# Interleaved class columns, scores ahead of the second projection, and split casts in a dilated-attention block

## The chip, the cores and the metric

The kernel runs on one core of one Trainium2 chip. A core has five engines that run their own instruction queues and meet at semaphores: TensorE (PE for matmuls, PEld for its weight loads), VectorE (DVE), ScalarE (ACT), GpSimd (POOL) and SyncE (SP, which here only issues DMAs). TensorE reads SBUF and writes PSUM. The metric is the device time of one execution in microseconds. Before the change three runs gave 694.15, 696.83 and 699.61 us; the median is 696.83 us.

## The reference, cut to what matters

For 8 batches of 512 tokens of width 128, the block computes `x + LN(attention(LN(x)))` and then adds `LN(FFN(LN(.)))`. The attention has 16 heads of width 64 and this mask:

```python
local = seg[None, :] == seg[:, None]          # same segment of 64 tokens
diff = jnp.abs(pos[None, :] - pos[:, None])
dil = (diff > 0) & (diff % 4 == 0) & (diff <= 4 * 64)
allowed = local | dil
```

The FFN is one 128x128 matrix (a base weight plus a small low-rank product) with a bias. A query thus sees its own segment (64 keys, "local") and the tokens of its own residue modulo 4 (its "class", 128 tokens of which the mask keeps those at most 256 away).

## The kernel before, in words

**Data.** x is normalised and transposed; it is held as two float16 parts whose sum is close to float32: `xT_hi`, `xT_lo` in token order, and `xC_hi`, `xC_lo` in class order (first the tokens of residue 0, then 1, 2, 3). Instead of queries and keys the kernel uses one matrix per head: `y = g x`, with `g` the product of the head's query and key weights, also in two parts. Scores are then products of y with x. Each product of two-part numbers is three matmuls: hi times hi, lo times hi, hi times lo.

**Steps.** The program is unrolled in steps; a step handles one *group* of two heads of one batch, 8 groups to a batch, 64 groups in all. Different parts of the work on one group stand in different steps (`LAG_Y`=5, `LAG_S`=6, `LAG_SHIFT`=7, `LAG_PV`=9, `LAG_TAIL`=10), so one step holds on TensorE, in this order: the mask and the first class scores of the group of `ps`; the first projection of the next group (`project(py, 0)`, L449 to L451); the other scores (`scores_middle`, `scores_end`, L455 and L462); the second projection (`project(py, 1)`); then for older groups the products with the probabilities (`attend_class` L499, `attend_local` L515), the shift that goes into the scores (`shift_class`, `shift_local`), and the output products (L524, float32). A step is counted here from its mask matmul (L472) to the next.

**Two kinds of step are different.** Once in 8 steps a step also transposes the x of a coming batch into the bank of the first projection (L554, called a *new step* here; 7 of the 64 steps of the main part). Once in 8 a step does the FFN of an older batch there (L560, L573, a *tail step*; 6 of the 64, two more at the end). In both, the second projection goes first and `project(py, 0)` follows after that bank has been read.

**The other engines.** Of a group's scores, VectorE forms a maximum for every query: it transposes blocks of 32x32 (`turned`, L797), takes maxima in two stages (`blk_max` L802, `quad_max` L810), adds an older group's output (`add_even`, L778 to L789), and finishes the maxima in `shifts` (L818 to L834): three reductions into `neg_max`, a transpose of 32x256 into `neg_maxT`, and a minimum of the class and the local part into `shift`. SyncE copies `shift` into one row of `y_lo` (L319), through which TensorE subtracts it from the scores. After that VectorE does whatever else its step has (statistics, normalisations), and only then the next `turned`. ScalarE copies the two projections out of PSUM (`y_sb` L690), casts them to `y_hi` (L694), casts the older probabilities to `p_hi` (L699), copies `z_sb` (L705), takes the exponential (L710) and scales the odd head's output (`u_sb` L720). GpSimd forms the low parts `y_lo` (L391) and `p_lo` (L398) and adds `att_odd` (L404). Every engine works in the order in which it was written.

Of the kernel before, what the change touches and what calls it, by code (L numbers as in the profile page):

```python
# [30 lines left out]
SEG = 64  # L31
# [8 lines left out]
HG = 2  # L40
# [54 lines left out]
def dilated_attention_lora_block(nc, x, w_q, w_k, w_v, w_o, ffn_w, ffn_b, lora_down, lora_up, down_aux, up_aux, out):  # L95
# [14 lines left out]
    with ExitStack() as ctx:  # L110
# [16 lines left out]
        mask = sb("mask", [P, P], BF16)  # L127
# [49 lines left out]
        y_hi = [sb(f"y_hi{i}", [P, HG, NP, DIL, 32], F16) for i in range(4)]  # L177
        y_lo = [sb(f"y_lo{i}", [P, HG, NP, DIL, 32], F16) for i in range(4)]
# [3 lines left out]
        neg_max = sb("neg_max", [32, 2 * P])  # L182
        neg_maxT = sb("neg_maxT", [32, 2 * P])
        shift = [sb(f"shift{i}", [HG * NP, P], F16) for i in range(2)]
# [43 lines left out]
        xC_hi_ready = sem("xC_hi_ready")  # L228
        xT_hi_ready = sem("xT_hi_ready")
        xT_ready = sem("xT_ready")  # L230
# [7 lines left out]
        quad_max_ready = sem("quad_max_ready")  # L238
        neg_max_ready = sem("neg_max_ready")
        neg_maxT_ready = sem("neg_maxT_ready")  # L240
# [54 lines left out]
        def _(sp):  # L295
# [6 lines left out]
            def step(i, s):  # L302
# [12 lines left out]
                if p.valid(TOTAL):  # L315

                    wait_step(sp, shift_ready, p, 1, 1)
                    row = y_lo[p.s % 4][0:1, :, :, :, :].rearrange("o h p r x -> o (h p) (r x)")
                    sp.dma_start(row, shift[p.s % 2][:]).then_inc(shift_placed[p.s % 2], 16)  # L319
# [25 lines left out]
        def _(pool):  # L345
# [4 lines left out]
            pool.memset(neg_max[:], 0.0)  # L350
# [5 lines left out]
            own = mask[:].rearrange("k (s i) -> k s i", i=SI)  # L356
            pool.affine_select(out=own, in_=own, compare_op=ALU.is_ge, fill=0.0, base=0,
                               pattern=[[-SI, N_SEG], [0, SI]], channel_multiplier=1).then_inc(const_step, 1)
# [20 lines left out]
            def step(i, s):  # L379
# [7 lines left out]
                if p.valid(TOTAL):  # L387
# [3 lines left out]
                    pool.tensor_tensor(y_lo[p.s % 4][:].rearrange("d h p r x -> d (h p r x)"), y_sb[p.s % 2][:].rearrange("d h n -> d (h n)"),  # L391
                                       y_hi[p.s % 4][:].rearrange("d h p r x -> d (h p r x)"), ALU.subtract).then_inc(y_lo_ready, 1)
                p = Pos(i, s, LAG_SHIFT + 1)
                if p.valid(TOTAL):

                    wait_step(pool, p_hi_ready, p, 1, 1)
# [45 lines left out]
        def _(pe):  # L442
            pe.wait_ge(const_ready, 1)

            def project(p, h):

                head = h * PAIRS_W + p.g
                xh, xl = (t[p.par][:].rearrange("d r (p x) -> d p r x", x=32) for t in (xC_hi, xC_lo))
# [4 lines left out]
            def class_scores(p, xC, y, end):  # L453
                for r in range(DIL):
                    pe.matmul(score[p.s % 2][:, r * HG * P:(r + 1) * HG * P], xC[p.par][:, r, :],  # L455
                              y[p.s % 4][:, :, :, r, :].rearrange("d h p x -> d (h p) x"), start=False, stop=end and r % 2 == 1, skip_group_check=True)

            def local_scores(p, xT, y, first, end):
                to = score[p.s % 2][:, CLS:SC].rearrange("k (h p t) -> k h p t", h=HG, p=NP)
                for pr in range(NP):  # L460
                    for half in range(2):
                        last = pe.matmul(to[half * SEG:(half + 1) * SEG, :, pr, :], xT[p.par][:, (2 * pr + half) * SEG:(2 * pr + half + 1) * SEG],  # L462
                                         y[p.s % 4][:, :, pr, :, half * SI:(half + 1) * SI],
# [3 lines left out]
            def scores_begin(p):  # L467
# [27 lines left out]
            def attend_class(p, h, first):  # L495
                for n, (xv, pr) in enumerate(parts):
                    for r in range(DIL):
                        col = (r * HG + h) * P
                        last = pe.matmul(z[h][:, r, :], xv[p.par][:, r, :], pr[p.s % 4][:, col:col + P],  # L499
# [35 lines left out]
            def step(i, s):  # L535
# [26 lines left out]
                elif py.valid(TOTAL):  # L562
# [399 lines left out]
```

## Time and profile before

| | |
|---|---|
| median of three runs | 696.83 us |
| the profiled execution | 697.42 us, span of its instructions 695.7 us |
| PE / PEld / DVE / ACT / POOL busy | 616.3 / 452.3 / 567.8 / 477.2 / 503.2 us |
| granted TensorE clock, mean | 0.954 |
| first mask matmul, last one | 44.8 us, 632.4 us |

The main part lies between 44.8 and 632.4 us; before it stands the setup (weights), after it the last batch's tail. A busy PE is not yet a PE at its peak, and averages hide that one kind of step has another limit than the next; the rows below are therefore taken from single steps.

### The profile page before, as it was taken

The page shows a single profiled execution, that of the slowest core. Times are in us where ns is not written, and L with a number is a line of the kernel's source. Part 1 is how long each engine was busy: PE and PEld are TensorE (multiplying, and loading weights), DVE is VectorE, ACT ScalarE, POOL GpSimd, SP SyncE. Part 2 cuts the span into 40 slices and gives each one's busy share as a digit, 9 for nine tenths or more (in the row PEclk, how much of TensorE's full clock was granted, in tenths as well). Part 3 has the DMA queues.
Part 4 walks back from the last instruction along what each step waited for, and adds up shares of the span by engine and source line. Part 5 has one row for each costly group of instructions (what it writes and reads, how often), then busy time and mean ns, then how long its engine had stood idle before and what let it go on. Part 6 is the DMA issues. An engine that isn't in the chain of part 4 may idle for free.

```text
span 695.7 us, 21519 instructions
## 1 busy us (share of the span) xinstructions
PE 616.3 (89%) x8677; PEld 452.3 (65%) x8677; DVE 567.8 (82%) x1531; ACT 477.2 (69%) x740; POOL 503.2 (72%) x297
## 2 busy tenths in 40 slices
PE   3775999999999989998999999998999899997731
PEld 1743667777677767776777767776777677776631
DVE  1537797799989998999989998999899998899343
ACT  1044678887778877887788787887788678886520
POOL 2023677888788787887888878878788788886352
PEclk9759999999999999999999999999999999999785
DMA  5000000001001000100001100100010000000000
GB/s 159 1 0 17 2 17 3 2 18 32 3 2 33 24 11 3 32 18 17 2 2 34 32 4 2 33 21 14 2 33 18 17 3 2 18 17 3 2 31 15
DMA packets 14199, 12.14 MB, mean 17 GB/s; under 512 B 2223, under 2 KB 11668, under 8 KB 14100
## 3 DMA queue, kind: packets, MB, share of 16 engines
q1 hardware_dynamic: 13632, 10.62, 5.0%
q8 instruction: 68, 1.11, 0.7%
q14 instruction: 31, 0.25, 0.1%
q10 hardware_dynamic: 468, 0.15, 0.1%
HBM read 6.44 MB, written 2.10 MB: 12 GB/s over the span
## 4 chain that ended last, share of the span: by engine, by line
PE 51%; DVE 29%; issue 8%; ACT 8%; POOL 2%; DMA 1%; ACTq 0%; POOLq 0%; DVEq 0%
PE work L524 11%; PE score L455 7%; DVE blk_max L802 6%; DVE turned L797 6%; PE work L499 6%; PE score L462 5%; PE work L449 4%; PE work L515 4%; PE score L472 3%; PE work L451 3%; PE work L450 3%; DVE quad_max L810 2%; ACT p_hi L699 2%; DVE att L789 2%; PE work L573 2%
## 5 line engine op out<-in xcount | busy, mean ns | idle before, releaser
L398 POOL TENSOR_TENSOR p_lo<-p,p_hi 128x1536 f16<-128x1536 f32 x64 | 198.8, 3106 | 0.9 <-ACT p_hi L699 0.9
L391 POOL TENSOR_TENSOR y_lo<-y_sb,y_hi 128x1024 f16<-128x1024 f32 x64 | 136.6, 2135 | 60.8 <-ACT y_hi L694 60.7
L690 ACT ACTIVATE y_sb<-work 128x512 f32<-128x512 f32 x128 | 76.4, 597 | 91.6 <-PE work L451 88.3
L797 DVE STREAM_TRANSPOSE turned<-score 128x1536 f32<-128x1536 f32 x64 | 113.3, 1770 | 27.4 <-PE score L462 27.4
L524 PE MATMUL work<-vo,z_sb 128*128 128x128 f32 x1024 | 131.3, 281 | 3.5 <-ACT z_sb L705 3.5
L524 PEld LDWEIGHTS work<-vo,z_sb 128*128 128x128 f32 x1024 | 119.1, 191 | 10.6 <-ACT z_sb L705 5.6
L802 DVE TENSOR_REDUCE blk_max<-turned 128x48 f32<-128x1536 f32 x64 | 112.2, 1753 | 2.2
L404 POOL TENSOR_TENSOR att_odd<-att_odd,u_sb 128x512 f32<-128x512 f32 x56 | 81.6, 1457 | 29.8 <-ACT u_sb L720 29.7
L710 ACT ACTIVATE p<-score,g_max 128x1536 f32<-128x1536 f32 x64 | 98.6, 1541 | 2.5 <-PE score L462 2.4
L720 ACT ACTIVATE u_sb<-work,rden 128x128 f32<-128x128 f32 x224 | 63.8, 368 | 49.7 <-DVE rden L785 49.7
L699 ACT ACTIVATE p_hi<-p 128x1536 f16<-128x1536 f32 x64 | 94.0, 1468 | 0.0
L705 ACT ACTIVATE z_sb<-work 128x512 f32<-128x512 f32 x128 | 68.5, 583 | 10.7 <-PE work L499 6.4
L694 ACT ACTIVATE y_hi<-y_sb 128x1024 f16<-128x1024 f32 x64 | 67.6, 1057 | 2.0
L789 DVE SCALAR_TENSOR_TENSOR att<-work,rden,att 128x128 f32<-128x128 f32 x224 | 66.6, 339 | 2.0
L449 PE MATMUL work<-xC_hi,g_hi 128*128 128x512 f16 x128 | 50.8, 397 | 8.2 <-DVE xC_lo L843 5.7
L810 DVE TENSOR_REDUCE quad_max<-blk_max 32x48 f32<-32x48 f32 x256 | 49.1, 192 | 8.1
L499 PE MATMUL work<-p_hi,xv_hi 128*128 128x128 f16 x512 | 51.1, 223 | 3.4 <-POOL p_lo L398 1.9
L450 PE MATMUL work<-xC_hi,g_lo 128*128 128x512 f16 x128 | 50.0, 391 | 0.0
L451 PE MATMUL work<-xC_lo,g_hi 128*128 128x512 f16 x128 | 50.0, 391 | 0.0
L499 PE MATMUL work<-p_lo,xv_hi 128*128 128x128 f16 x512 | 50.0, 220 | 0.0
L499 PE MATMUL work<-p_hi,xv_lo 128*128 128x128 f16 x512 | 50.0, 220 | 0.0
L472 PE MATMUL score<-mask,ident_b 128*128 128x512 bf16 x128 | 39.6, 392 | 8.3 <-ACT p L710 5.0
(138 smaller groups left out, 1111.4 us busy)
## 6 DMA issues: line engine op xcount, KB each, us to landing
x_in<-_attn_hidden_states_dram SPq DMA_DIRECT2D x8, 256.0 KB, 3.0
xn<-xn SPq DMA_DIRECT2D x32, 64.0 KB, 2.3
x_res<-_attn_hidden_states_dram SPq DMA_DIRECT2D x8, 256.0 KB, 2.6
out_dram<-x_out SPq DMA_DIRECT2D x8, 256.0 KB, 2.1
y_lo<-shift SPq DMA_DIRECT2D x64, 2.0 KB
wq_sb<-in_L_attn_w_q_dram SPq DMA_DIRECT2D x1, 512.0 KB, 4.8
wk_sb<-in_L_attn_w_k_dram SPq DMA_DIRECT2D x1, 512.0 KB, 5.8
wv_sb<-in_L_attn_w_v_dram SPq DMA_DIRECT2D x1, 512.0 KB, 7.2
```

The source lines that it names most:

```text
L391: pool.tensor_tensor(y_lo[p.s % 4][:].rearrange("d h p r x -> d (h p r x)"), y_sb[p.s % 2][:].rearrange("d h n -> d (h n)"), y_hi[p.s % 4] ...
L398: pool.tensor_tensor(p_lo[p.s % 4][:], p32[p.s % 2][:], p_hi[p.s % 4][:], ALU.subtract).then_inc(p_ready, 1)
L404: pool.tensor_tensor(att_odd[p.par][:], att_odd[p.par][:], u_sb[p.s % 2][:], ALU.add).then_inc(added_odd, 1)
L449: pe.matmul(work[h][:], g_hi[:, head, :], xh, start=True, stop=False)
L499: last = pe.matmul(z[h][:, r, :], xv[p.par][:, r, :], pr[p.s % 4][:, col:col + P], start=h == first and n == 0 and r == 0, stop=h != first ...
L524: last = pe.matmul(work[h][:, r * P:(r + 1) * P], z_sb[p.s % 2][h][:, r * P:(r + 1) * P], vo[:, h * PAIRS_W + p.g, :], start=True, stop=True)
L690: act.activation(y_sb[py.s % 2][:, h, :], work[h][:], ACT.Copy).then_inc(y_copied, 1)
L699: act.activation(p_hi[ph.s % 4][:], p32[ph.s % 2][:], ACT.Copy).then_inc(p_hi_ready, 1)
L710: act.activation(p32[pm.s % 2][:], score[pm.s % 2][:], ACT.Exp, scale=exp_scale).then_inc(exp_ready, 1)
L789: last = dve.scalar_tensor_tensor(att[p.par][:, r, :], u[:, r, :], rden[0][:, r:r + 1], att[p.par][:, r, :], ALU.mult, ALU.add)
L797: dve.transpose(turned[:], score[p.s % 2][:]).then_inc(turned_ready, 1)
L802: dve.tensor_reduce(blk_max[:], turned[:].rearrange("q (b k) -> q b k", k=32), AX_X, ALU.max).then_inc(blk_max_ready, 1)
```

## The change

1. **Class columns interleaved.** The score columns of the four classes stood one class after the other. Now classes 0 and 1 (and 2 and 3) alternate within a bank in runs of 16 columns. `mask` is widened to 256 columns for it, `y_hi` and `y_lo` are stored by segment, and the class matmuls write, and `attend_class` reads, runs of 16 with a step of 32. The column sums and counts of all matmuls are unchanged.
2. **Maxima joined by reductions.** With class and local blocks now in the same order, `shifts` joins them in a reduction (`both_max` to `neg_max`, float16), and the last step is a transpose of 32x32 that yields `shift` itself.
3. **All scores in front of the second projection** on TensorE in every step; in tail steps `scores_end` now stands behind the FFN matmul.
4. **p_hi in two parts** on ScalarE: the local 512 columns between the two `y_sb` copies, the class 1024 columns where the whole cast was.
5. **xC from SBUF.** `xC_hi` and `xC_lo` are made by ScalarE from `xT_hi` and `xT_lo` in SBUF, later in the step; VectorE's `xC_lo` subtraction is gone, and the transposed x in PSUM is read only twice.

The core of the diff:

```diff
             def project(p, h):
-                xh, xl = (t[p.par][:].rearrange("d r (p x) -> d p r x", x=32) for t in (xC_hi, xC_lo))
+                xh, xl = (t[p.par][:].rearrange("d r (g i) -> d g r i", i=SI) for t in (xC_hi, xC_lo))
...
             def class_scores(p, xC, y, end):
                 for r in range(DIL):
-                    pe.matmul(score[p.s % 2][:, r * HG * P:(r + 1) * HG * P], xC[p.par][:, r, :],
-                              y[p.s % 4][:, :, :, r, :].rearrange("d h p x -> d (h p) x"), start=False, stop=end and r % 2 == 1, skip_group_check=True)
+                    half = score[p.s % 2][:, r // 2 * 512:(r // 2 + 1) * 512].rearrange("k (g r i) -> k g r i", r=2, i=SI)
+                    pe.matmul(half[:, :, r % 2, :], xC[p.par][:, r, :],
+                              y[p.s % 4][:, :, :, r, :].rearrange("d h g i -> d (h g) i"), start=False, stop=end and r % 2 == 1, skip_group_check=True)
...
+                if py.valid(TOTAL) and py.g == 0:
+                    wait_batch(pe, xC_ready, py, 2, 2)
...
                 if ps.valid(TOTAL):
                     scores_middle(ps)
-                    if new or tail:
-                        scores_end(ps)
                 if tail:
...
+                if ps.valid(TOTAL):
+                    scores_end(ps)
                 if py.valid(TOTAL):
                     bank_free(py, prev, 1)
                     project(py, 1)
-                if ps.valid(TOTAL) and not (new or tail):
-                    scores_end(ps)
                 if new:
-                    wait_batch(pe, xT_ready, p, 1, 1)
+                    wait_batch(pe, xT_lo_ready, p, 1, 1)
...
             def shifts(p):
...
+                for half in range(2):
+                    dve.tensor_reduce(both_max[:, :, half, :, 1], loc[:, half], AX_X, ALU.max)
+                for t in range(2):
+                    last = dve.tensor_reduce(both_max[:, :, :, t, 0], cls[:, :, :, t], AX_X, ALU.max)
+                last.then_inc(both_max_ready, 2)
...
+                dve.tensor_reduce(neg_max[:], both_max[:].rearrange("x c s t m -> x (c s t) m"), AX_X, ALU.max, negate=True).then_inc(neg_max_ready, 1)
...
+                dve.transpose(shift[p.s % 2][:], neg_max[:]).then_inc(shift_ready, 1)
```

**TensorE, an ordinary step, from the low part of the class scores to the second head's products** (L455 and L462 are scores, L449 to L451 a projection, L499 `attend_class`, L515 `attend_local`). Before:

```order
L455 MATMUL score<-y_hi,xC_lo 128x256 x4
L462 MATMUL score<-y_hi,xT_hi 64x2x64 x8
L449 MATMUL work<-xC_hi,g_hi 128x512 [waits u_scaled]
L450 MATMUL work<-xC_hi,g_lo 128x512
L451 MATMUL work<-xC_lo,g_hi 128x512
L462 MATMUL score<-y_hi,xT_lo 64x2x64 x8
L499 MATMUL work<-p_hi,xv_hi 128x128 [waits y_copied,xv_ready,p_ready]
```

and now:

```order
L456 MATMUL score<-y_hi,xC_lo 128x16x16 x4
L463 MATMUL score<-y_hi,xT_hi 64x2x64 x8
L463 MATMUL score<-y_hi,xT_lo 64x2x64 x8
L449 MATMUL work<-xC_hi,g_hi 128x512 [waits u_scaled]
L450 MATMUL work<-xC_hi,g_lo 128x512
L451 MATMUL work<-xC_lo,g_hi 128x512
L500 MATMUL work<-p_hi,xv_hi 128x128 [waits y_copied,xv_ready,p_ready]
```

The two groups of local scores have come together, and the second projection now stands directly in front of the products with the probabilities.

**ScalarE, a new step, from the copy of the transposed x to u_sb.** Before:

```order
L675 ACTIVATE xC_hi<-work 128x512 [waits shifted,xT_done]
L676 ACTIVATE xT_hi<-work 128x512
L690 ACTIVATE y_sb<-work 128x512 [waits y_lo_ready,y_done] x2
L694 ACTIVATE y_hi<-y_sb 128x1024 [waits shifted,y_copied]
L699 ACTIVATE p_hi<-p 128x1536 [waits z_done,exp_ready]
L705 ACTIVATE z_sb<-work 128x512 [waits u_done,z_done] x2
L710 ACTIVATE p<-score,g_max 128x1536 [waits p_ready,shifted]
L720 ACTIVATE u_sb<-work,rden 128x128 [waits added_odd,rden_ready]
```

and now:

```order
L678 ACTIVATE xT_hi<-work 128x512 [waits shifted,xT_done]
L692 ACTIVATE y_sb<-work 128x512 [waits y_lo_ready,y_done]
L697 ACTIVATE p_hi<-p 128x512 [waits z_done,exp_ready]
L692 ACTIVATE y_sb<-work 128x512 [waits y_lo_ready,y_done]
L702 ACTIVATE y_hi<-y_sb 128x1024 [waits shifted,y_copied]
L704 ACTIVATE p_hi<-p 128x1024
L708 ACTIVATE xC_hi<-xT_hi 128x512 [waits xT_hi_ready]
L714 ACTIVATE z_sb<-work 128x512 [waits u_done,z_done] x2
L719 ACTIVATE p<-score,g_max 128x1536 [waits p_ready,shifted]
L723 ACTIVATE xC_lo<-xT_lo 128x512 [waits xT_lo_ready]
L733 ACTIVATE u_sb<-work,rden 128x128 [waits added_odd,rden_ready]
```

The class copies have moved from the front of the step to behind the casts and behind the exponential, and a part of the `p_hi` cast stands between the two `y_sb` copies (in every step).

**VectorE, `shifts`.** Before:

```order
L818 TENSOR_REDUCE neg_max<-quad_max 32x4x8 [waits neg_maxT_ready,quad_max_ready]
L822 TENSOR_REDUCE neg_max<-quad_max 32x2x8 x2
L826 STREAM_TRANSPOSE neg_maxT<-neg_max 32x256 [waits shift_ready,neg_max_ready]
L834 TENSOR_TENSOR shift<-neg_maxT 8x128 [waits shift_placed1,y_lo_ready,neg_maxT_ready]
```

and now:

```order
L832 TENSOR_REDUCE both_max<-quad_max 32x8x2 [waits neg_max_ready,quad_max_ready]
L832 TENSOR_REDUCE both_max<-quad_max 32x8x2
L834 TENSOR_REDUCE both_max<-quad_max 32x16 x2
L838 TENSOR_REDUCE neg_max<-both_max 32x32 [waits shift_ready,both_max_ready]
L843 STREAM_TRANSPOSE shift<-neg_max 32x32 [waits shift_placed0,y_lo_ready,neg_max_ready]
```

The number of dependent stages has stayed at three; the tensor-tensor minimum is gone and the transpose is an eighth as wide. The DMA of `shift` on SyncE now takes 32 rows of 32 instead of 8 of 128.

## Rows read from the trace of the kernel before

**Rows 1.** Stretches: one ordinary step; sum of eight steps from 417.76. Start:end, length, busy.

```profile
428.64:437.42 8.78, 8.78 (x135) 6.49 (x133) 8.01 (x26) 7.17 (x11) 7.78 (x6) 1.00 0.01 2
...
sum 75.43, PE 72.76 PEld 53.36 DVE 69.00 ACT 58.76 POOL 62.47; mean PE 9.10 PEld 6.67 DVE 8.62 ACT 7.34 POOL 7.81
```

**Rows 2.** Timeline of TensorE, ordinary step from 455.07: start, length, operation.

```profile
456.59 0.60 PE L455 MATMUL score<-y_hi,xC_lo 128*128 128x256 f16 x4
...
457.47 0.39 PE L449 MATMUL work<-xC_hi,g_hi 128*128 128x512 f16 x1
...
458.57 0.40 PE L499 MATMUL work<-p_hi,xv_hi 128*128 128x128 f16 x4
...
459.35 0.29 PE L515 MATMUL work<-p_hi,xv_hi 64*128 64x64 f16 x8
459.47 0.28 PE L515 MATMUL work<-p_hi,xv_lo 64*128 64x64 f16 x8
```

**Rows 3.** Timeline of TensorE, new step from 472.77 (idle before, releaser in brackets).

```profile
474.80 0.66 PE L554 MATMUL work<-ident,xn 128*128 128x128 f32 x4 [0.99 <-DVE att L789]
...
475.30 0.60 PE L455 MATMUL score<-y_hi,xC_lo 128*128 128x256 f16 x4
...
476.07 0.39 PE L462 MATMUL score<-y_hi,xT_lo 128*64 128x128 f16 x8
...
476.40 0.39 PE L449 MATMUL work<-xC_hi,g_hi 128*128 128x512 f16 x1
...
478.04 0.39 PE L449 MATMUL work<-xC_hi,g_hi 128*128 128x512 f16 x1 [0.82 <-DVE xC_lo L843]
...
478.70 0.39 PE L499 MATMUL work<-p_hi,xv_hi 128*128 128x128 f16 x4
...
479.55 0.29 PE L515 MATMUL work<-p_hi,xv_hi 64*128 64x64 f16 x8
...
482.49 2.05 PE L524 MATMUL work<-vo,z_sb 128*128 128x128 f32 x16 [0.27 <-ACT z_sb L705]
```

**Rows 4.** Timeline of ScalarE in the ordinary step of rows 2.

```profile
458.33 0.60 ACT L690 ACTIVATE y_sb<-work 128x512 f32<-128x512 f32 x1 [0.94 <-PE work L451]
458.96 1.06 ACT L694 ACTIVATE y_hi<-y_sb 128x1024 f16<-128x1024 f32 x1
459.92 1.47 ACT L699 ACTIVATE p_hi<-p 128x1536 f16<-128x1536 f32 x1
461.30 1.06 ACT L705 ACTIVATE z_sb<-work 128x512 f32<-128x512 f32 x2
```

**Rows 5.** Timeline of VectorE in the ordinary step from 463.85, ahead of the new step.

```profile
464.40 0.17 DVE L785 RECIPROCAL rden<-work 128x4 f32<-128x4 f32 x1
...
468.98 1.77 DVE L797 STREAM_TRANSPOSE turned<-score 128x1536 f32<-128x1536 f32 x1
```

**Rows 6.** Groups by line and form: count, busy us, mean ns of one.

```profile
L826 DVE STREAM_TRANSPOSE neg_maxT<-neg_max 32x256 f32<-32x256 f32 x64 | 27.7, 432 | 2.2
...
L834 DVE TENSOR_TENSOR shift<-neg_maxT 8x128 f16<-8x128 f32 x64 | 23.4, 366 | 2.2
L818 DVE TENSOR_REDUCE neg_max<-quad_max 32x32 f32<-32x128 f32 x64 | 22.5, 351 | 0.1
...
L822 DVE TENSOR_REDUCE neg_max<-quad_max 32x16 f32<-32x32 f32 x128 | 17.5, 172 | 0.0
```

**Rows 7.** Timeline of the setup: first copies of the transposed x, first weight transpose.

```profile
16.76 0.60 ACT L675 ACTIVATE xC_hi<-work 128x512 f16<-128x512 f32 x1 [0.60 <-PE work L554]
...
18.49 0.68 DVE L843 TENSOR_TENSOR xC_lo<-work,xC_hi 128x512 f16<-128x512 f32 x1
...
19.32 0.45 PE L638 MATMUL score<-ident,wq_sb 128*128 128x128 f32 x1 [2.59 <-DVE xC_lo L843]
```

**Rows 8.** Timeline of TensorE, tail step from 417.76: the first output product.

```profile
426.72 2.05 PE L524 MATMUL work<-vo,z_sb 128*128 128x128 f32 x16 [0.27 <-ACT z_sb L705]
```

**Rows 9.** Waits of the whole run: who for whom, us, times, longest.

```profile
PE score L455 <- DMA y_lo<-shift: 3.2, 2, 2.7
```

More of the change, by code:

```diff
@@ L176, in dilated_attention_lora_block @@
         y_sb = [sb(f"y_sb{i}", [P, HG, 512]) for i in range(2)]
-        y_hi = [sb(f"y_hi{i}", [P, HG, NP, DIL, 32], F16) for i in range(4)]
-        y_lo = [sb(f"y_lo{i}", [P, HG, NP, DIL, 32], F16) for i in range(4)]
+        y_hi = [sb(f"y_hi{i}", [P, HG, N_SEG, DIL, SI], F16) for i in range(4)]
+        y_lo = [sb(f"y_lo{i}", [P, HG, N_SEG, DIL, SI], F16) for i in range(4)]
         turned = sb("turned", [P, SC])
@@ L181, in dilated_attention_lora_block @@
         quad_max = sb("quad_max", [32, 4, NBLK])
-        neg_max = sb("neg_max", [32, 2 * P])
-        neg_maxT = sb("neg_maxT", [32, 2 * P])
-        shift = [sb(f"shift{i}", [HG * NP, P], F16) for i in range(2)]
+        both_max = sb("both_max", [32, HG * NP, 2, DIL // 2, 2])
+        neg_max = sb("neg_max", [32, HG * NP * DIL], F16)
+        shift = [sb(f"shift{i}", [32, 32], F16) for i in range(2)]
         p32 = [sb(f"p32{i}", [P, SC]) for i in range(2)]
@@ L317, in step @@
                     wait_step(sp, shift_ready, p, 1, 1)
-                    row = y_lo[p.s % 4][0:1, :, :, :, :].rearrange("o h p r x -> o (h p) (r x)")
+                    row = y_lo[p.s % 4][0:1, :, :, :, :].rearrange("o h g (t r) i -> o (h g t) (r i)", r=2)
                     sp.dma_start(row, shift[p.s % 2][:]).then_inc(shift_placed[p.s % 2], 16)
@@ L561, in step @@
                     last.then_inc(hidT_done, 1)
-                elif py.valid(TOTAL):
+                if py.valid(TOTAL) and py.g == 0:
+                    wait_batch(pe, xC_ready, py, 2, 2)
+                if py.valid(TOTAL) and not (new or tail):
                     bank_free(py, prev, 0)
@@ L682, in step @@
                     act.activation(hidT[:], work[0][:], ACT.Copy).then_inc(hidT_ready, 1)
-                if py.valid(TOTAL):
-                    for n in range(HG):
+                for n in range(HG):
+                    if py.valid(TOTAL):
                         h = 1 - n if turned_first else n
@@ L710, in step @@
                     act.activation(p32[pm.s % 2][:], score[pm.s % 2][:], ACT.Exp, scale=exp_scale).then_inc(exp_ready, 1)
+                if p.g == G_XT and p.valid(TOTAL):
+                    wait_batch(act, xT_lo_ready, p, 1, 1)
+                    act.activation(xC_lo[p.par][:], xT_lo[p.par][:].rearrange("d (j r) -> d r j", r=DIL), ACT.Copy).then_inc(xC_ready, 1)
                 if pv.valid(TOTAL):
@@ L820, in shifts @@
[L820 to L824 removed]
+                wait_step(dve, neg_max_ready, p, 1, 0)
+                cls = quad_max[:, :, 0:CLS // 32].rearrange("x k (t c s) -> x c s t k", t=2, s=2)
@@ L833, in shifts @@
-                of_local = neg_maxT[0:rows, P:2 * P].rearrange("q (s r i) -> q r s i", r=DIL, s=2)
-                dve.tensor_tensor(shift[p.s % 2][:].rearrange("q (r s i) -> q r s i", r=DIL, s=2), of_class, of_local, ALU.min).then_inc(shift_ready, 1)
+                dve.transpose(shift[p.s % 2][:], neg_max[:]).then_inc(shift_ready, 1)
             def step(i, s):
```

79 lines of the change are left out of this document (36 added, 43 removed).

## The prediction

> **What bounds the kernel now.** I read the table of stretches first, step by step. The reader is to see in [rows 1] that an ordinary step is wall to wall TensorE: 8.78 us long, 8.78 us busy, at a granted clock of 1.00 (the 2.4 GHz level). VectorE is next, 69.00 of 75.43 us in eight steps, so whatever TensorE gains has to leave it time. Then the timelines. [Rows 2] show what an ordinary step's stretch around the second projection costs, start to start. [Rows 3] show the new step, where TensorE stands still three times: 0.99 us for VectorE's `add_even` (L789), 0.82 us for VectorE's `xC_lo`, 0.27 us for ScalarE's `z_sb`. [Rows 4] give ScalarE's chain, [rows 5] VectorE's lateness ahead of a new step, [rows 6] the pieces of `shifts`, [rows 7] the setup, [rows 8] the tail step's wait, [rows 9] the DMA of the shift.
>
> The profiled execution took 697.42 us, 0.6 us above the median of 696.83; the sum is made against it.
>
> **The change part by part.** The main part has 64 steps: 7 new, 6 tail, 3 in which the pipeline fills, the last one, and 47 ordinary ones; 14 of those stand in pairs ahead of a new step, 33 do not.
>
> *Ordinary steps.* In [rows 2] the low class scores, the first local group, the projection and the second local group take 456.59 to 458.57, 1.98 us. In the new order the two local groups adjoin, as they do today in a new step: [rows 3] from 475.30 to 476.40, 1.10 us, and a projection there takes 478.04 to 478.70, 0.66 us. Together 1.76 us, 0.22 less, because one entry to and one exit from the half-width tiles go away. Some is given back: the projection now stands directly ahead of L499, so that L515 waits for the second `y_sb` copy. A new step has just this order today: L499 to L515 takes 0.85 us in [rows 3] against 0.78 in [rows 2]. Net 0.15 us.
>
> The rest of the step has to follow. The second `y_sb` starts 0.86 us after its projection (457.47 in [rows 2], 458.33 in [rows 4]); the projection starts at 457.69 instead, so the copies and `y_hi` come 0.22 later. From start to start `p_hi` takes 1.38 us for 1536 columns and `y_hi` 0.96 for 1024 [rows 4], so 512 columns cost 0.42 and a piece of 512 by itself 0.54. The two parts are 1.50 us, 0.12 more. The first stands where ScalarE idles 0.94 us before the second `y_sb` [rows 4]; without that cover it would cost 0.54. The second takes 0.96 instead of 1.38. So `z_sb` starts 0.20 earlier, TensorE comes for it 0.15 earlier, and `p_lo` on POOL sees its input at about the old time; `y_lo`, queued ahead of it there, starts 0.22 later into slack. 33 x 0.15 = **5.0 us**. Bounds: 0 if the copy comes 0.15 later than I think, 0.22 if L515 doesn't wait.
>
> *Strips of 16.* Class scores, projections and `attend_class` now read or write runs of 16 elements. I cost that at nothing. L515 already writes runs of 16 floats to PSUM: eight of its 64-column matmuls start within 0.12 us [rows 2] (459.35 to 459.47), two at a time, which is 2.1 columns a ns for each half, as near full rate as the 512-column matmuls are. L462 already reads `y` in runs of 16. The Trainium skill, "PSUM — Partial Sum Buffer", section Specifications (TRN2), says that any non-contiguous access pattern slows matmuls significantly; these L515 rows do not bear that out for runs of 16. By it the sum would be that of the second rival.
>
> *VectorE's shifts.* Removed: 351 + 2 x 172 + 432 + 366 ns, 1.49 us [rows 6] (the 366 is a mean; several are long). Added: two local reductions of 172; two class ones and the joining one of 64 elements in, between the 172 of 32 in and the 351 of 128 in, taken at 232; a transpose whose width is an eighth of the 432 ns one, between 54 and 432, taken at 200, as most of a short instruction is fixed. Sum 1.24 us, 0.25 less; bounds 0.9 less and 0.3 more. In an ordinary step VectorE does not bind, so this counts only in the next term.
>
> *Pairs ahead of a new step.* VectorE carries normalisations there and falls behind: L785 comes 0.55 us into the step, the next `turned` 5.13 us into it [rows 5], and TensorE waits 0.99 us in the new step [rows 3]. Scores that are ready earlier bring VectorE's first half forward, and the shorter `shifts` is a gain on this path. Bounds of this gain are 0 and 0.99; I take 0.30, nearest to the 0.25 of `shifts`. With 0.15 from the first step of the pair, 0.45. The first pair has no such lateness and yields 2 x 0.15. 6 x 0.45 + 0.3 = **3.0 us**.
>
> *New steps, from the transposes to the output.* [Rows 3] have 474.80 to 482.49, 7.69 us. The wait for `xC_lo` goes: ScalarE copies once, VectorE subtracts once, and the first projection can follow the second. What is late next is ScalarE: `p_hi`'s first part now delays the second `y_sb`, and `xC_hi` stands in front of `z_sb`. The chain: 0.50 to the class scores, 1.10, 0.86 to `y_sb`, 0.60 for it, 0.54 for the part of `p_hi`, 0.63 for the other `y_sb` with `y_hi`'s start, 0.96, 0.96, 0.54 for `xC_hi` (512 columns from SBUF; 0.60 long when read from PSUM in [rows 7]), 0.63 to L524: 7.32 us, 0.37 less. 7 x 0.37 = **2.6 us**; bounds 0 and the 0.82 of the wait. `xC_lo` behind the exponential delays `u_sb` by at most 0.54; TensorE wants `xC` in the next step only.
>
> *Setup.* The weight transposes wait for the same two copies, 2.59 us [rows 7]. Without `xC_hi` (0.60) and `xC_lo` (0.68), less what they overlap: **1.1 us**, between 0 and 1.28.
>
> *Fill, tail steps, drain.* The first shift DMA keeps TensorE waiting 2.7 us [rows 9]; its scores now come a projection earlier. I take **1.0 us**, between 0 and 2.7. In tail steps L524 waits for `z_sb` [rows 8]; moving `scores_end` behind the FFN matmul covers the wait for VectorE's bias addition, but the same ScalarE chain ends last, as long as before within 0.12: 0, between 0.27 gained and 0.3 lost. The drain: 0. The shift DMA has four times as many rows; TensorE waits for it only twice in the run [rows 9], so in the steady steps it has slack, and it is issued earlier: 0.
>
> The sum: 5.0 + 3.0 + 2.6 + 1.1 + 1.0 = 12.7, and 697.4 - 12.7 = **684.7 us**.
>
> **The rivals.**
>
> *ScalarE takes it all.* If the second `y_sb`, or `z_sb` behind it, is 0.15 us later than reckoned, every ordinary step stays at 8.78 us, and new steps gain nothing since their chain is ScalarE's already. For it: `z_sb` and TensorE meet within 0.05 us in my reckoning, and new and tail steps wait for it today [rows 3, 8]. Against it: ScalarE is busy 58.76 of 75.43 us [rows 1]. Left are 6 x 0.3 + 1.1 + 1.0 = 3.9: 693.5 us.
>
> *Strips are slow: slower than before.* The matmuls that get runs of 16 stream 3 x 4 x 256 + 6 x 512 + 24 x 128 = 9216 columns in a step; at 0.66 us for three of 512 [rows 3] that is 4.0 us. A tenth more costs 0.40 us in each of 64 steps, 25 us: 710 us. It decides from 5% on (0.20 x 64 = 12.7). For it: no row has a matmul that reads and writes runs of 16 at once, with full-width tiles. Against it: L515 and L462 as above. The skill's rule named above is this rival.
>
> *VectorE is freed altogether.* If the scores that come earlier take away the 0.99 wait, 6 x 0.69 more: 680.6 us.
>
> *It doesn't do what it says:* the five small reductions may cost as much as what they replace. Then the pairs lose 6 x 0.25: 686.2 us, inside the forecast's own range.
>
> **How the numbers follow.** A measurement of this kernel can tell about 1% from no change, 7 us. Forecast, with the last case in it: 0.68, within 681 to 690; VectorE freed: 0.09; ScalarE takes it all: 0.16; strips: 0.07. The predicted time is the forecast's, 684.7. The range goes from 677 (VectorE freed, and the 0.22 us kept in ordinary steps, 3 us more) to 693, which takes in most of the ScalarE case; strips are left out. Faster by over 1% means below 689.9: nearly all of the first two, 0.75. Within 1%: the ScalarE case and the forecast's upper end, 0.18. Slower: 0.07.
>
> **What would show it.** Ordinary steps of 8.6 us, both local groups in a row, L499 to L515 0.85 us; `shifts` nearer 1.2 us than 1.5 us; new steps with no wait for `xC`, but L524 waiting for `z_sb`; L554 still waiting for L789's successor, 0.6 to 0.8 us. It is wrong if a 256-column class matmul takes more than 0.11 us from start to start, if L515 waits more than 0.2 us, or if TensorE waits for the shift DMA in steady steps.

## The result

The changed kernel takes **676.55 us** (median of six runs, 674.38 to 680.16) against 696.33 us before (694.15 to 699.61): ratio 0.9716 [0.9674, 0.9758], 19.8 us less. The forecast of 684.7 had the direction right and two thirds of the size; the time lies 0.45 us below the low end of its range, which is less than the six runs differ by.

The profiled execution took 680.16 us, the longest of the six, so the two traces differ by 17.25 us of span only. The page of after: its span, its first table, and the chain that ended last by engine.

```profile
span 678.4 us, 21653 instructions
...
PE 607.2 (90%) x8677; PEld 458.7 (68%) x8677; DVE 539.4 (80%) x1587; ACT 487.4 (72%) x812; POOL 496.0 (73%) x296
...
PE 71%; DVE 13%; issue 7%; ACT 5%; POOL 2%; DMA 1%; ACTq 0%; POOLq 0%; DVEq 0%
```

VectorE lost 28 us of busy time, ScalarE gained 10 (the second piece of `p_hi`, the copies). Stretches of after: an ordinary step, a new step, a tail step. Behind start, end and length stand the busy time of PE, PEld, DVE, ACT and POOL with their numbers of instructions, the granted clock, and the share and GB/s of the DMA engines.

```profile
441.97:450.56 8.59, 8.57 (x135) 6.55 (x133) 7.76 (x28) 7.26 (x12) 6.94 (x5) 1.00 0.10 33
385.96:396.93 10.97, 9.44 (x138) 6.84 (x137) 9.36 (x33) 8.25 (x15) 8.98 (x6) 1.00 0.01 2
405.53:416.19 10.66, 10.38 (x146) 7.87 (x145) 7.90 (x21) 7.70 (x13) 9.01 (x5) 1.00 0.01 3
```

Before, the three took 8.78 us, 11.64 and 10.88. TensorE in the ordinary step of after, to be laid beside [rows 2]:

```profile
443.49 0.60 PE L456 MATMUL score<-y_hi,xC_lo 128*128 128x256 f16 x4
444.01 0.41 PE L463 MATMUL score<-y_hi,xT_hi 128*64 128x128 f16 x8
444.26 0.39 PE L463 MATMUL score<-y_hi,xT_lo 128*64 128x128 f16 x8
444.58 0.39 PE L449 MATMUL work<-xC_hi,g_hi 128*128 128x512 f16 x1
...
445.24 0.39 PE L500 MATMUL work<-p_hi,xv_hi 128*128 128x128 f16 x4
...
446.10 0.29 PE L517 MATMUL work<-p_hi,xv_hi 64*128 64x64 f16 x8
```

The two local groups adjoin; class scores to projection's end take 443.49 to 445.24, 1.75 us against 1.98, and L500 to L517 takes 0.86. ScalarE in the same step, beside [rows 4]:

```profile
443.69 0.60 ACT L692 ACTIVATE y_sb<-work 128x512 f32<-128x512 f32 x1
444.18 0.62 ACT L697 ACTIVATE p_hi<-p 128x512 f16<-128x512 f32 x1
445.44 0.60 ACT L692 ACTIVATE y_sb<-work 128x512 f32<-128x512 f32 x1 [0.64 <-PE work L451]
446.07 1.06 ACT L702 ACTIVATE y_hi<-y_sb 128x1024 f16<-128x1024 f32 x1
447.04 1.04 ACT L704 ACTIVATE p_hi<-p 128x1024 f16<-128x1024 f32 x1
447.98 1.06 ACT L714 ACTIVATE z_sb<-work 128x512 f32<-128x512 f32 x2
448.94 1.54 ACT L719 ACTIVATE p<-score,g_max 128x1536 f32<-128x1536 f32 x1
```

From the second `y_sb` to the exponential's start it takes 3.50 us; the exponential ends at 450.48, and the next mask matmul starts at 450.56. **That is a ring:** mask matmul, second projection, `y_sb`, `y_hi`, `p_hi`, `z_sb`, exponential, and the next mask matmul, which waits for the exponential. Before, the part from the second `y_sb` to the exponential took 3.92 us (from 458.33 in [rows 4]), and the same ring was the step. The exponential of that step ran from

```profile
462.25 1.54 ACT L710 ACTIVATE p<-score,g_max 128x1536 f32<-128x1536 f32 x1
```

to 463.79, and TensorE's output products and next mask matmul stand at

```profile
461.92 2.05 PE L524 MATMUL work<-vo,z_sb 128*128 128x128 f32 x16
463.85 0.60 PE L472 MATMUL score<-mask,ident_b 128*128 128x512 bf16 x2
```

with no idle time shown, since the output products are drawn as running up to that time. The same two rows in the ordinary step of after:

```profile
448.67 2.05 PE L526 MATMUL work<-vo,z_sb 128*128 128x128 f32 x16
450.56 0.59 PE L473 MATMUL score<-mask,ident_b 128*128 128x512 bf16 x2
```

The stretch takes 1.93 us before and 1.89 now. I read these 0.04 us as the wait for the exponential, which has gone; e4, e5 and e2, which also cast `p_hi` whole, show 1.92 or 1.93 there, e1, e3 and e11, which split it, 1.89. From [rows 2], mask to projection is 2.40 us (455.07 to 457.47), and from there to the next mask matmul 6.38: 8.78 us in all. Any cut of a step adds up to it; what tests the ring is whether the 6.38 stays as it is when the 2.40 is made longer (e2 and e5). The wall-to-wall TensorE that the prediction read in [rows 1] was a tie between TensorE and this ring. That is the theory of the experiments: **an ordinary step is the longer of TensorE's work and of the ring**. Its rival is the reading with which the prediction begins: TensorE's work alone sets the step, and the split of `p_hi` is worth a few hundredths.

### The profile page after: what moved, and what is told of

Read it like the earlier page. It is cut to its first block, busy times and chain, and to the rows that moved or that the text cites. A ratio compares the mean times of both kernels' runs of the same rounds, so it can differ in the third digit from the quotient of the medians.

```text
span 678.4 us, 21653 instructions
## 1 busy us (share of the span) xinstructions
PE 607.2 (90%) x8677; PEld 458.7 (68%) x8677; DVE 539.4 (80%) x1587; ACT 487.4 (72%) x812; POOL 496.0 (73%) x296
## 3 DMA queue, kind: packets, MB, share of 16 engines
q1 hardware_dynamic: 15680, 10.62, 5.3%
## 4 chain that ended last, share of the span: by engine, by line
PE 71%; DVE 13%; issue 7%; ACT 5%; POOL 2%; DMA 1%; ACTq 0%; POOLq 0%; DVEq 0%
PE work L526 15%; PE score L456 11%; PE work L500 10%; PE score L463 7%; PE work L517 7%; PE work L449 4%; PE score L473 3%; PE work L450 3%; PE work L451 3%; DVE blk_max L815 2%; DVE turned L810 2%; PE work L576 2%; DVE att L802 1%; ACT y_sb L692 1%; ACT p_hi L704 1%
## 5 line engine op out<-in xcount | busy, mean ns | idle before, releaser
L526 PE MATMUL work<-vo,z_sb 128*128 128x128 f32 x1024 | 131.6, 282 | 2.9 <-ACT z_sb L714 2.9
L526 PEld LDWEIGHTS work<-vo,z_sb 128*128 128x128 f32 x1024 | 119.5, 192 | 9.4 <-ACT z_sb L714 4.4
L404 POOL TENSOR_TENSOR att_odd<-att_odd,u_sb 128x512 f32<-128x512 f32 x56 | 74.8, 1336 | 22.8 <-ACT u_sb L733 22.8
L704 ACT ACTIVATE p_hi<-p 128x1024 f16<-128x1024 f32 x64 | 66.7, 1042 | 0.0
L500 PE MATMUL work<-p_hi,xv_hi 128*128 128x128 f16 x512 | 50.8, 222 | 5.0 <-POOL p_lo L398 1.8
L449 PE MATMUL work<-xC_hi,g_hi 128*128 128x512 f16 x128 | 50.8, 397 | 1.2 <-DVE g_lo L935 1.2
L500 PEld LDWEIGHTS work<-p_hi,xv_hi 128*128 128x128 f16 x512 | 33.3, 98 | 26.4 <-issue 8.9
L500 PE MATMUL work<-p_lo,xv_hi 128*128 128x128 f16 x512 | 50.2, 221 | 0.0
L500 PE MATMUL work<-p_hi,xv_lo 128*128 128x128 f16 x512 | 50.2, 221 | 0.0
L451 PE MATMUL work<-xC_lo,g_hi 128*128 128x512 f16 x128 | 49.9, 390 | 0.0
```

Of the source, the lines that this page charges most:

```text
L404: pool.tensor_tensor(att_odd[p.par][:], att_odd[p.par][:], u_sb[p.s % 2][:], ALU.add).then_inc(added_odd, 1)
L449: pe.matmul(work[h][:], g_hi[:, head, :], xh, start=True, stop=False)
L500: last = pe.matmul(z[h][:, r, :].rearrange("d (g i) -> d g i", i=SI), xv[p.par][:, r, :], pr[p.s % 4][:, col:col + 2 * P].rearrange("k (g ...
L526: last = pe.matmul(work[h][:, r * P:(r + 1) * P], z_sb[p.s % 2][h][:, r * P:(r + 1) * P], vo[:, h * PAIRS_W + p.g, :], start=True, stop=True)
L704: act.activation(p_hi[ph.s % 4][:, 0:CLS], p32[ph.s % 2][:, 0:CLS], ACT.Copy).then_inc(p_hi_ready, 1)
```

## The experiments

I number the parts of the change: 1, 2 the column order and the joined reduction with its narrow transpose (`shifts`); 3 the scores ahead of the second projection; 4 `p_hi` in two pieces; 5 the sorted copies from SBUF. The second column says which parts a kernel has. Step lengths, in us, are of the same steps of the main part, counted from 0: 36 (ordinary), 38 (new), 40 (tail) and 39 (behind new).

| kernel | parts | median us | ratio to before | ordinary | new | tail | behind new |
|---|---|---|---|---|---|---|---|
| before | none | 696 | 1 | 8.78 | 11.64 | 10.88 | 8.78 |
| e4 | 1, 2 | 690.18 | 0.9919 [0.9889, 0.9949] | 8.77 | 11.25 | 10.73 | 8.78 |
| e5 | 3 | 696.96 | 1.0022 [0.9994, 1.005] | 9.00 | 11.38 | 10.65 | 9.00 |
| e11 | 3, 4, 5 | 689.34 | 0.9899 [0.9866, 0.9932] | 8.59 | 11.25 | 11.03 | 8.60 |
| e1 | 1, 2, 4, 5 | 681.38 | 0.9794 [0.9767, 0.982] | 8.73 | 10.84 | 10.40 | 8.74 |
| e2 | 1, 2, 3, 5 | 693.47 | 0.9966 [0.995, 0.9982] | 9.00 | 10.59 | 10.65 | 9.00 |
| e3 | 1, 2, 3, 4 | 679.93 | 0.9766 [0.9744, 0.9788] | 8.59 | 11.13 | 10.78 | 8.69 |
| after | all | 676.55 | 0.9716 [0.9674, 0.9758] | 8.59 | 10.97 | 10.66 | 8.60 |
| e9 | all, one edit | 676.50 | 0.9701 [0.9663, 0.9738] | 8.59 | 10.98 | 10.40 | 8.60 |
| e7 | all, one edit | 674.16 | 0.9693 [0.9646, 0.9741] | 8.59 | 10.48 | 10.64 | 8.86 |
| e6 | all, one edit | 671.15 | 0.9656 [0.9602, 0.971] | 8.59 | 10.62 | 10.51 | 8.60 |
| e8 | e6 with e7 | 672.72 | 0.9662 [0.961, 0.9714] | 8.59 | 10.32 | 10.49 | 8.85 |
| e10 | e6, e9, new place | 670.84 | 0.9627 [0.9588, 0.9666] | 8.59 | 10.36 | 10.36 | 8.60 |

**e1: part 3 undone.**

```diff
                 if py.valid(TOTAL):
                     bank_free(py, prev, 1)
                     project(py, 1)
+                if ps.valid(TOTAL) and not (new or tail):
+                    scores_end(ps)
```

(and `scores_end` of new and tail steps back ahead of the FFN matmul)

> The changed kernel with the second half of the local scores put back behind the second projection in ordinary steps; the split p_hi, the new shifts and the copies stay. Ring theory (an ordinary step is the longer of TensorE's own work and of the ring mask matmul, first projection, y_sb, y_hi, p_hi, z_sb, exponential, next mask matmul): TensorE again has its extra entry and exit of the half-width tiles, 0.19 to 0.22 us a step, and the ring is no longer the bound, so ordinary steps take 8.75 to 8.80 us and the kernel about 685.5 us. Rival (the order of the scores is worth nothing and the gain comes from the shorter shifts and the split): ordinary steps stay at 8.6 us, 677 us.

Measured: ordinary steps 8.73 us, 681.38 us, 4 us less than the ring theory's total. TensorE is now busy for all of it:

```profile
369.64:378.37 8.73, 8.73 (x135) 6.50 (x133) 7.84 (x28) 7.43 (x12) 7.11 (x5) 1.00 0.13 33
```

So 8.73 is what TensorE's old order needs by itself, and the other 0.05 us of the 8.78 was the tie; e4, which has the same order without the split, stays at 8.77. The total was lower mostly because tail and new steps came out 0.26 and 0.13 us shorter than in after; the tail step became e9.

**e2: part 4 undone.**

```diff
-                    if n == 0 and ph.valid(TOTAL):
-                        ...
-                        act.activation(p_hi[ph.s % 4][:, CLS:SC], ...)
...
-                    act.activation(p_hi[ph.s % 4][:, 0:CLS], ...)
+                    act.activation(p_hi[ph.s % 4][:], p32[ph.s % 2][:], ACT.Copy).then_inc(p_hi_ready, 1)
```

> The changed kernel with p_hi cast in one piece of 1536 columns behind y_hi, as before; all else as changed. Ring theory: the scores in front of the projection put it 2.61 us behind the mask matmul instead of 2.40, and without the split the rest of the ring takes 6.38 us, so ordinary steps take 8.95 to 9.00 us, longer than the 8.78 of the kernel before; L526 waits about 0.4 us for z_sb in each, and the kernel takes about 694 us. Rival (the prediction's reading, in which the split only delays or spares a few hundredths): ordinary steps stay at 8.6 us, 677 us.

Measured: 9.00 us and 693.47 us, as the ring theory had it: 2.62 us to the projection and 6.38 behind it. TensorE's weight loads in the run's list of waits (us, times, longest):

```profile
PEld work L526 <- ACT z_sb L712: 28.7, 60, 0.8
```

In after the same row reads 4.4, 9, 0.6. Splitting `p_hi` is worth 16.9 us with the other parts there, more than any other part. Only ordinary steps gain by it (0.41 us each): a new step is 0.38 us shorter in e2 than in after, since VectorE is less late behind longer steps and TensorE waits 0.38 us for it at L556 instead of 0.84.

**e5: part 3 alone, on the kernel before** (`scores_end(ps)` moved ahead of `project(py, 1)`, nothing else).

> The kernel before with one edit: the second half of the local scores stands in front of the second projection in all steps. p_hi in one piece, the old shifts and the old copies stay. Ring theory: TensorE saves 0.19 us, but its projection stands 2.61 us behind the mask matmul instead of 2.40, and 6.38 us of ScalarE chain follow, so ordinary steps become longer, 8.95 to 9.00 us against 8.78, and the kernel slower than before, 702 to 706 us. Rival (TensorE alone bounds the step): ordinary steps 8.6 us, 688 us.

Measured: ordinary steps 9.00 us, as the ring theory had it, with TensorE idle for the rest:

```profile
380.42:389.42 9.00, 8.68 (x135) 6.54 (x133) 8.54 (x27) 7.17 (x11) 7.12 (x5) 1.00 0.10 32
```

The total missed, though: not slower, 696.96 us. What ordinary steps lost (8.8 us, and 2.3 more in steps where the shift DMA came late) was mostly given back in new steps (2.1), tail steps (1.4) and the three steps of the fill (3.5). The mechanism is shown; that all of it would come through in the time was wrong. Parts 3 and 4 need each other: of ordinary steps 4 gives 0.05 without 3, 3 takes 0.22 without 4, both give 0.19.

**e4 and e11: parts 1 and 2 alone, and undone alone.** e4 keeps only the first, e11 all but the first:

```diff
-                dve.transpose(neg_maxT[:], neg_max[:]).then_inc(neg_maxT_ready, 1)
...
-                dve.tensor_tensor(shift[p.s % 2][:].rearrange(...), of_class, of_local, ALU.min).then_inc(shift_ready, 1)
+                dve.tensor_reduce(neg_max[:], both_max[:].rearrange("x c s t m -> x (c s t) m"), AX_X, ALU.max, negate=True).then_inc(neg_max_ready, 1)
...
+                dve.transpose(shift[p.s % 2][:], neg_max[:]).then_inc(shift_ready, 1)
```

> The kernel before with the interleaved class columns and the joined reduction alone; the order of the scores, p_hi in one piece and the copies from PSUM are as before. Theory A (VectorE's shorter shifts, 1.22 us against 1.49, took away the 0.09 and 0.15 us that TensorE waited for VectorE in some of the ordinary steps): ordinary steps without such a wait stay at 8.78 us, those with one come down to 8.78, new steps start their output weights 0.1 to 0.2 us earlier, 693.5 to 694.5 us. Theory B (the earlier scores did that): no difference, 696.3 us. If strips of 16 cost anything on TensorE, slower than 696.3.

> The changed kernel with the old column order, the old reductions and the 32x256 transpose in VectorE's shifts (1.49 us instead of 1.22); the order of the scores, the split p_hi and the copies from SBUF stay. Theory A (VectorE is the second bound wherever it carries a normalisation, and the shorter shifts are what gave TensorE time there): ordinary steps without VectorE's extra work stay at 8.59, those ahead of new steps and the new steps together lose 0.6 us or more per batch, tail steps 0.1, in all 5 to 8 us, 682 to 684 us. Theory B (VectorE has slack since it now waits for TensorE): no difference, 676.6 us.

Measured: e4 690.18 us, e11 689.34: theory A in both, and too small in both. By itself the shorter `shifts` gives 5.8 us, with the other parts 12.8. In e4 the main part gains in the steps where VectorE is late (per batch 0.09 in one ordinary step, 0.15 in the second step of a pair, 0.39 in the new and 0.15 in the tail step; the other ordinary steps gain less than 0.01). In e11 TensorE's steps are 0.19 shorter than before, so VectorE has that much less slack and its lateness shows. Its waits:

```profile
PEld work L554 <- DVE att L800: 9.1, 7, 1.5
...
PEld score L455 <- DMA y_lo<-shift: 6.8, 6, 2.2
PEld work L560 <- DVE att L800: 6.2, 7, 3.8
PEld work L449 <- DVE att L800: 6.0, 11, 0.7
```

In after L449 has no row for `att`, L556 (the L554 of before) 6.7, and L456's wait for the shift DMA 2.2, 2 times. In e11's steps 34 and 35 that DMA landed late, which makes up 2.2 of the 12.8 us. Why, I can't say; it was not tried. After's own four lines of `shifts`, against [rows 6] (count, busy us, mean ns):

```profile
L834 DVE TENSOR_REDUCE both_max<-quad_max 32x16 f32<-32x64 f32 x128 | 26.3, 242 | 0.0
L832 DVE TENSOR_REDUCE both_max<-quad_max 32x16 f32<-32x32 f32 x128 | 16.6, 166 | 0.1
L838 DVE TENSOR_REDUCE neg_max<-both_max 32x32 f16<-32x64 f32 x64 | 13.3, 207 | 2.2
L843 DVE STREAM_TRANSPOSE shift<-neg_max 32x32 f16<-32x32 f16 x64 | 12.8, 199 | 2.4 <-DVE neg_max L838 0.3
```

69.0 us against 91.1 in [rows 6].

**e3: part 5 undone** (`xC_hi` by ScalarE and `xC_lo` by VectorE from PSUM, ahead of the projection).

```diff
-                    dve.tensor_tensor(xT_lo[p.par][:], work[0][:], xT_hi[p.par][:], ALU.subtract).then_inc(xT_lo_ready, 1)
+                    dve.tensor_tensor(xT_lo[p.par][:], work[0][:], xT_hi[p.par][:], ALU.subtract)
+                    wait_batch(dve, xC_ready, p, 1, 1)
+                    dve.tensor_tensor(xC_lo[p.par][:], work[0][:]..., xC_hi[p.par][:], ALU.subtract).then_inc(xT_lo_ready, 1)
```

> The changed kernel with the sorted copies xC_hi and xC_lo made from PSUM by ScalarE and VectorE ahead of the projection, as before; all else as changed. Theory A (the 0.49 us that a new step lost between transposes and output comes from the order and the split, the copies only took 1.0 us from the setup): setup 1.0 us longer, new steps at most 0.1 us longer, 678.5 us. Theory B (the prediction's: the wait for xC_lo was what the new step lost): new steps 0.4 to 0.5 us longer with a wait of L500 or L449 for xC_lo, setup 1.0 us longer, 681 us.

Measured: 679.93 us, 3.4 more. The wait for `xC_lo` is back in all seven new steps, 0.8 us each on the matmuls:

```profile
PE work L449 <- DVE xC_lo L842: 5.8, 7, 0.8
```

and yet new steps are only 0.16 us longer (the step behind 0.09, tail steps 0.12), nearer to theory A's 0.1 than to theory B's 0.4 to 0.5: without the wait TensorE stands still 0.41 us for ScalarE's `z_sb` at L526 instead. The total lies between the two theories. Theory B is wrong only with the split in place. From the transposes to the first output product a new step takes 7.69 us in e5, which has neither the split nor the copies, 7.26 in e2 (copies alone), 7.35 in e3 (split alone) and 7.18 in after. The copies give 0.43 us, the split 0.34, and both 0.51, because they shorten the same chain. The setup term holds: L641 (L638 before) waits 1.5 us in after, 2.6 in e3 and in [rows 7].

**e6, e7, e8: is ScalarE the bound of new steps?** ScalarE in after's new step:

```profile
390.28 0.60 ACT L692 ACTIVATE y_sb<-work 128x512 f32<-128x512 f32 x1 [1.08 <-PE work L451]
390.77 0.62 ACT L697 ACTIVATE p_hi<-p 128x512 f16<-128x512 f32 x1
391.29 0.59 ACT L692 ACTIVATE y_sb<-work 128x512 f32<-128x512 f32 x1
...
393.82 0.66 ACT L708 ACTIVATE xC_hi<-xT_hi 128x512 f16<-128x512 f16 x1
394.39 1.06 ACT L714 ACTIVATE z_sb<-work 128x512 f32<-128x512 f32 x2
```

It idles 1.08 us ahead of the first `y_sb`, and both new pieces of work stand on the way from there to `z_sb`. e6 moves the first, e7 the second, e8 both:

```diff
+                if turned_first and ph.valid(TOTAL):
+                    p_hi_local()
                 for n in range(HG):
```

```diff
                     act.activation(p32[pm.s % 2][:], score[pm.s % 2][:], ACT.Exp, scale=exp_scale).then_inc(exp_ready, 1)
                 if p.g == G_XT and p.valid(TOTAL):
+                    wait_batch(act, xT_hi_ready, p, 1, 1)
+                    act.activation(xC_hi[p.par][:], ...).then_inc(xC_ready, 1)
```

> The changed kernel with one edit: in new and tail steps the local part of p_hi stands ahead of the first y_sb on ScalarE, where ScalarE idles 1.08 us (new) and 2.35 us (tail), not between the two y_sb. If ScalarE's chain from the projection to z_sb bounds these steps: new steps 0.4 to 0.5 us shorter, tail steps 0.1 to 0.2, 4 us in all, 672.5 us. Rival (VectorE or TensorE ends last there): no difference, 676.6 us.

> The changed kernel with one edit: xC_hi is copied behind the exponential, beside xC_lo, and no longer stands ahead of z_sb. If ScalarE's chain bounds the new step: the wait of L526 for z_sb (0.42 us) goes, 7 x 0.42 = 2.9 us, 673.7 us. Rival (the next step's projection then waits for the copies, or u_sb behind them comes late): no difference or slower, 676.6 us or more.

> Both edits of the two runs before together: p_hi's local part ahead of the first y_sb in new and tail steps, and xC_hi behind the exponential. If ScalarE's chain bounds new steps and nothing stands close behind it: 0.6 to 0.7 us from each new step and 0.1 to 0.2 from each tail step, 671.5 us. Rival (TensorE's own work, or VectorE's bias addition, ends last once 0.4 us are gone): no more than the better of the two, 673 us.

Measured: e6 takes 0.35 from each new and 0.15 from each tail step, e7 0.49 from each new step, e8 0.65 and 0.17. So ScalarE's chain is the bound there. e7 and e8 give 0.26 back in the next step, where the first projection waits for a copy that is now late (weight loads of e8):

```profile
394.21 0.10 PEld L449 LDWEIGHTS work<-xC_hi,g_hi 128*128 128x128 f16 x1 [0.35 <-ACT xC_lo L727]
```

So e8's new steps are 0.29 us shorter than e6's and the steps behind them 0.25 longer. The medians, 672.72 and 671.15, don't tell the two apart; their intervals overlap.

**e9: the tail step's old order.**

```diff
                     scores_middle(ps)
+                    if tail:
+                        scores_end(ps)
```

> The changed kernel with one edit: in the six tail steps the second half of the local scores stands in front of the FFN matmul again, as before the change; ordinary and new steps stay as changed. Theory A (in a tail step the FFN matmul between the two local halves costs one more entry and exit of the half-width tiles, and puts both projections and the ScalarE chain behind them 0.25 us later): tail steps 10.40 us instead of 10.66, 6 x 0.25 = 1.5 us less, 675 us. Theory B (the prediction's: the move covers the wait for VectorE's bias addition, 0.63 us, so it is worth nothing or a gain): tail steps as changed or up to 0.4 us longer, 676.6 to 679 us.

Measured: tail steps 10.40 us, 0.26 less, theory A. In after the second local half starts at 408.83 and the projection at 409.18, 3.65 us into the step:

```profile
408.83 0.41 PE L463 MATMUL score<-y_hi,xT_lo 128*64 128x128 f16 x8
409.18 0.39 PE L449 MATMUL work<-xC_hi,g_hi 128*128 128x512 f16 x1
```

In e9 it starts 3.40 us in. The cover that the prediction reckoned with is there: the two projections stand 0.65 us apart in after (409.18 and 409.83) and 0.95 in e9. But the first `y_sb`, from which ScalarE's chain runs on, comes 0.26 us later (4.51 us into the step against 4.25). The span is 4.0 us shorter, but the median, 676.50, is not: 6 x 0.26 = 1.5 us is less than the executions of one kernel differ by.

**e10: the candidate.** e6 and e9, with `xC_hi` copied right behind `xT_hi`, in ScalarE's idle time.

> The candidate: the changed kernel with p_hi's local part ahead of the first y_sb in new and tail steps, xC_hi copied directly behind xT_hi where ScalarE idles (xC_lo stays behind the exponential), and the old place of the second local half in tail steps. If the idle time in front of the first y_sb (1.08 us) takes both copies (0.66 and 0.66 us, 1.2 start to start): new steps 10.35 us, the step behind them keeps its 8.59 us, tail steps 10.25, which is 8 to 9 us less than the changed kernel's span loses nothing elsewhere: 7 x 0.62 + 6 x 0.41 = 6.8 us, 670 us. Rival (both copies together make the first y_sb late, or TensorE's own work ends last): no better than 672 us.

Measured: 670.84 us, ratio 0.9627 [0.9588, 0.9666], clear of the changed kernel's interval. Both copies fit ahead of `y_sb`:

```profile
384.90 0.68 ACT L696 ACTIVATE xC_hi<-xT_hi 128x512 f16<-128x512 f16 x1
385.49 0.62 ACT L691 ACTIVATE p_hi<-p 128x512 f16<-128x512 f32 x1
386.01 1.19 ACT L705 ACTIVATE y_sb<-work 128x512 f32<-128x512 f32 x2
...
389.42 1.08 ACT L720 ACTIVATE z_sb<-work 128x512 f32<-128x512 f32 x2 [0.19 <-PE work L500]
```

`z_sb` now waits for TensorE. New steps take 10.36 and the step behind keeps 8.60. Against e6 the medians don't tell it apart, the step lengths do (0.26 a new step, 0.15 a tail step).

## Why the prediction missed

Between the two traces, by the prediction's terms (predicted, then measured):

| term | predicted | measured |
|---|---|---|
| ordinary steps outside pairs | 5.0 | 6.6 |
| pairs ahead of new steps | 3.0 | 3.8 |
| new steps | 2.6 | 4.6 |
| setup | 1.1 | 1.6 |
| fill (with the step behind it) | 1.0 | 0.4 |
| tail steps | 0 | 1.3 |
| drain | 0 | -1.0 |
| sum, spans | 12.7 | 17.25 |

What failed is the size of three terms: ordinary steps (5.0, measured 6.6), new steps (2.6, measured 4.6) and tail steps (0, measured 1.3). The tie at the mask matmul was left out, VectorE's lateness was put in too few steps, and ScalarE's chain in new steps was taken too long.

- **Ordinary steps: TensorE's saving was right, the term too small.** The merge gave 0.23 us for 0.22, and the wait of L517 took the 0.07 to 0.08 that I took off, so the output products come 0.15 us earlier in the step, as forecast (6.70 us into it against 6.85). But 8.59 is 0.19 below 8.78, not 0.15: the missing 0.04 was the tie to the exponential, which no row of waits shows because TensorE ended at the same time (1.93 and 1.89 us above; e1: 8.73). And seven of these steps gained 0.28, as a VectorE wait of 0.09 in them went away. I took one step for all 33; a list of all steps' lengths would have shown 8.87 in every eighth.
- **The split of `p_hi`.** The sum used it rightly: `z_sb` was to come 0.20 us earlier, and came 0.22 earlier (6.01 us into the step against 6.23). But it appeared there as 0.12 us of extra work under a cover, not as what lets part 3 pay at all: e2 and e5 stand at 9.00 without it. The rival "ScalarE takes it all" named the right engine, and would have left the step at 8.78; without the split the ring takes it to 9.00.
- **Pairs and tail steps: VectorE's lateness.** [Rows 5] were read as lateness ahead of the new step only, and the tail step's [rows 8] as ScalarE's chain alone. e4 shows that the shorter `shifts` (1.49 us to 1.22, I had 1.24) pay in four steps of a batch, 0.78 us in all, 0.15 of it in the tail step. Tail steps at 0 was wrong: they lost 0.22 each, although the moved scores cost them 0.26 (e9). The cover that I saw in that move is real, but the chain behind the first `y_sb` ends last.
- **New steps.** The chain to L526 was the right one and took 7.18 us, not 7.32; of the 0.14, 0.11 is the first `y_sb` to the part of `p_hi`, 0.49 us start to start where I wrote 0.60. L556 also starts 0.16 earlier in the step, which I had counted with the pairs. The reason that I gave, the wait for `xC_lo`, is worth 0.43 on this chain without the split (e5 to e2), but only 0.17 on top of it (e3 to after).
- **Setup** lost the 1.1 us that I reckoned (2.6 to 1.5 at the weight transposes); another 0.65 is the wait for a weight's DMA, 10.3 to 9.6 us, which lies between 8.8 and 10.9 us in all the traces. The **fill** gave 0.4 us, although the wait for the first shift DMA fell from 2.74 to 1.45; as the fill takes 33.0 to 37.5 us in all the traces, 0.4 says little. The **drain** differs between any two traces, see below.
- **Strips of 16 cost nothing**, as forecast. Class matmuls take 277 ns in both kernels, and e4, which has the strips, keeps the old step of 8.77 to 8.78 us. The Trainium skill, "PSUM — Partial Sum Buffer", section Specifications (TRN2), says that a non-contiguous access pattern slows matmuls significantly; this trace does not agree for runs of 16.
- From the spans' 17.25 to the medians' 19.8 is 2.5 us: the profiled execution of before was 1.1 above its median, that of after 3.6.

The range failed because its low end added VectorE's wait and the merge, but nothing for tail steps, nor for the late steps outside the pairs.

## What to carry to other kernels

Where an engine is busy for a whole step, also add up the ring through the other engines: a tie shows no wait, and an edit that puts one member of the ring later costs its full time unless another is shortened. Here parts worth +0.05 and -0.22 us alone gave 0.19 together, and the ring in after again ends within 0.1 us of TensorE, so the next cut needs both. Measure every step's length before multiplying one step by their count, and price a shortened engine in all steps where it is late.

## What the chip showed

- **The last operation of the old `shifts` was held by GpSimd.** L834 of before has a median of 279 ns, but in eight steps it takes 0.64 to 1.28 us, and in those it starts well before POOL's `p_lo` ends and itself ends 0.14 to 0.15 us after it (one pair: `p_lo` ends at 457.55, L834 at 457.69). In the other 56 steps no `p_lo` runs beside it, or for at most its last 0.03 us. After's transpose, which took its place, takes 0.20 us in every step, in most of them while `p_lo` runs. So part 2 removed more than the median of a `tensor_tensor`: 5.6 us more of VectorE's time in 64 steps. The Trainium skill, "SBUF — State Buffer", section Who interferes with whom, says that a VectorE instruction with two SBUF inputs contends with a GpSimd instruction that reads SBUF, and that the second one is blocked; the trace agrees.
- **The clock of the drain differs between executions.** The last stretch of two traces with nearly the same work there, after and then e8 (PEclk is the third number from the end):

```profile
614.10:678.40 64.30, 32.14 (x428) 26.70 (x427) 29.69 (x101) 18.81 (x38) 27.37 (x21) 0.73 0.04 13
```

```profile
609.20:670.70 61.50, 29.27 (x428) 24.36 (x427) 29.72 (x101) 18.59 (x38) 27.40 (x21) 0.77 0.04 14
```

A mean granted clock of 0.73 against 0.77, 64.3 us against 61.5, with TensorE idle half of the time in both. The clock is not all of it: e6's drain takes 62.96 us, also at 0.73. The ordinary steps, at a granted 1.00, repeat to 0.01 us from trace to trace. Over whole executions of after, the longest two (680.16 and 678.9 us) have mean granted clocks of 0.949 and 0.950, the shortest three (674.38 to 674.99) 0.957 to 0.959. That the spread of some 6 us between executions of one kernel arises in the fill and the drain is therefore likely, but not shown, as there is one trace of each kernel. An effect of 1 us is read from step lengths.
